# A fused scan block and Hadamard feed-forward: four changes at once, in the statistics, the resident weights, the order of projection steps and the last butterfly stage

## What was changed

- Statistics of the second normalisation of a chunk (`f`): VectorE computes them in slot 29 and not 25, GpSimd's part moves from state 14 to state 15, ScalarE's application from slot 29 to 31.
- Six weight tiles (`ft` 2 to 7) get buffers of their own for the last two chunks, in memory that the scan has left. They are loaded in the pass of chunk 14's feed-forward and read for both chunks; the other tiles stay in the two-buffer ring.
- The 16 steps of the first two pairs of the hidden projection are dealt out otherwise over slots 0 to 3: none in slot 0, eight in slot 1 (five before and three after the transposes of h), three in slot 2, five in slot 3; before 2, 6, 2, 6.
- The fourth butterfly stage (stride 8) is left to TensorE, which adds or subtracts two tiles in PSUM: two steps for each of the 16 tiles of W_down and not one. In the start, VectorE takes 400 and not 384 of the 512 columns, GpSimd's first product and the statistics of chunk 1 change places, delta of chunk 0 gets its softplus straight from PSUM, and `da0` is computed only for chunks that carry a state over.

```diff
+    KEPT = range(2, 8)
+    kept_ug, kept_wd = {}, {}
+    with ExitStack() as once:
+        once.enter_context(nc.sbuf_tensor("tail_pad0", [P, 8 * KT * T + 7 * T + 3 * TB * DM + TB * DI + DT * DM], F32))
+        for place, i in enumerate((4, 5, None, 1, 2, 0, 3)):
+            if i is None:
+                once.enter_context(nc.sbuf_tensor("tail_pad1", [P, DT, T], F32))
+            else:
+                kept_ug[i] = once.enter_context(nc.sbuf_tensor(f"kept_ug{i}", [P, 4, KT, P], F32R))
+                kept_wd[i] = once.enter_context(nc.sbuf_tensor(f"kept_wd{i}", [P, 2, DM], F32R))
...
+        conv = {0: sb("conv0", [P, DT, T])}
+        delta[0] = sb("delta0", [P, DT, T])
+        u = sb("u", [P, DT, T])
...
+        def kept(no):
+
+            j, ft = divmod(no, HT)
+            return ft - KEPT.start if j >= NCH - 2 and ft in KEPT else None
+
+        RINGED = [no for no in range(NCH * HT) if kept(no) is None]
+        RING_NO = {no: i for i, no in enumerate(RINGED)}
+
+        def ug_tile(no):
+            return wug[RING_NO[no] % 2] if kept(no) is None else kept_ug[kept(no)]
+
+        def wd_tile(no):
+            return wd[RING_NO[no] % 2] if kept(no) is None else kept_wd[kept(no)]
...
-        PE_HID = {0: (0, range(0, 2)), 1: (0, range(2, 8)), 2: (1, range(0, 2)), 3: (1, range(2, 8)),
+        PE_HID = {0: (0, range(0, 5)), 1: (0, range(5, 8)), 2: (1, range(0, 3)), 3: (1, range(3, 8)),
...
-        steps_of = lambda o: 1 if GROUPS[o // KT][0] == "down" else KT
-        HAD_EVAC[0, 0] += [2]
+        steps_of = lambda o: 2 if GROUPS[o // KT][0] == "down" else KT
+        HAD_EVAC[0, 0] += [1, 2]
...
-                room = (1 + k % 2 if k < 11 else 4 if k < 16 else 2) if c == 0 else 2
+                room = (2 + 2 * (k % 2) if k < 11 else 4 if k < 16 else 2) if c == 0 else 2
...
-        DVE_COLS = 384
+        DVE_COLS = 400
+        TURNED = 14
...
-            tiles = slice(0, TILES) if i is None else slice(TILES // 2 * i, TILES // 2 * (i + 1))
-            src, dst = (w_down, pong) if stride in (1, 4) else (pong, w_down)
+            tiles = slice(TILES // 2 * i, TILES // 2 * (i + 1))
+            src, dst = (w_down, pong) if stride == 2 else (pong, w_down)
...
+            def free_kept(i):
+
+                wait_first(sp, y_gated, NCH - 1, sp_passed)
+                if i in (1, 2, 3):
+                    wait_first(sp, scan_done, NQ * NST * NCH, sp_passed)
+                if i in (4, 5):
+                    wait_first(sp, h_turned, TB * NST * NCH, sp_passed)
+
             def load_ug(j, ft):
                 no = j * HT + ft
-                if no >= 2:
-                    wait_first(sp, ug_mm, no - 1, sp_passed)
+                if kept(no) is not None:
+                    if j == NCH - 2:
+                        free_kept(kept(no))
+                        sp.dma_start(kept_ug[kept(no)][:, :, :, :].bitcast(F32), scratch_ug[ft, :, :, :].rearrange("p s (k m) -> p s k m", k=KT)
+                                     ).then_inc(ug_kept[kept(no)], 16)
+                    return
+                i = RING_NO[no]
+                if i >= 2:
+                    wait_first(sp, ug_mm, RINGED[i - 2] + 1, sp_passed)
                 if no == 0:
                     for part in ("r_hi", "r_lo"):
                         wait_first(sp, had_stored[part], 16 * SETS.count("r"), sp_passed)
-                sp.dma_start(wug[no % 2][:, :, :, :].bitcast(F32), scratch_ug[ft, :, :, :].rearrange("p s (k m) -> p s k m", k=KT)).then_inc(ug_in[no % 2], 16)
+                sp.dma_start(wug[i % 2][:, :, :, :].bitcast(F32), scratch_ug[ft, :, :, :].rearrange("p s (k m) -> p s k m", k=KT)).then_inc(ug_in[i % 2], 16)
...
+                if kept(no) is None:
+                    pe.wait_ge(ug_in[RING_NO[no] % 2], 16 * (RING_NO[no] // 2 + 1))
+                else:
+                    pe.wait_ge(ug_kept[kept(no)], 16)
...
-                    src, last, minus = w_down[:, KT * GROUPS[g][1] + r, :], True, 0
+                    tile = KT * GROUPS[g][1] + r
+                    src, last, minus = w_down[:, tile % (TILES // 2) + TILES // 2 * i, :], i == 1, tile // (TILES // 2) * i
...
-                    if front is not None:
-                        in_proj("hid", front, *PE_HID[0])
                     return
                 if k == 1:
                     if ff is not None:
                         turn_f(ff)
                     if front is not None:
-                        in_proj("hid", front, *PE_HID[1])
+                        in_proj("hid", front, *PE_HID[0])
                     if back is not None:
                         turn_h(back, NST - 1, 1)
+                    if front is not None:
+                        in_proj("hid", front, *PE_HID[1])
...
+                    e = act.activation(delta[j % 2][:, dt, :], dt_bank(j, pair)[:, a, :], ACT.Identity if j else ACT.Softplus, bias=b_dt[:, dt:dt + 1])
...
+                if restarts(j):
+                    return
+                act.wait_ge(da0_raw, decay_no(j))
...
+                if c == 0 and k == 0:
+                    normalise("x", xb, xb, 1, xn_done)
...
-                if k == 29 and back is not None:
+                if k == 31 and back is not None:
...
-                softplus(0)
-                normalise("x", xb, xb, 1, xn_done)
                 act.wait_ge(setup_d, 2)
-                first_decay(0)
...
+                if k == 29 and back is not None:
+                    f_stats(back)
...
-                if k == 25 and back is not None:
-                    f_stats(back)
...
-                for i, stride in enumerate((1, 2, 4)):
-                    butterfly(dve, 1, stride, mine, turned_dve, 8 + 2 * i)
+                butterfly(dve, 1, 1, mine, turned_dve, 8)
+                butterfly(dve, 1, 2, mine, turned_dve, 10)
                 dve.wait_ge(had_setup, 5)
-                for o in range(2):
-                    had_low(o)
+                had_low(0)
+                butterfly(dve, 1, 4, mine, turned_dve, 12)
                 dve.wait_ge(m_evac, M_NO["dt", 0, 2] + 1)
                 for t in da:
                     dve.memset(t[:, :, 0:1], 0.0).then_inc(da_zeroed, 1)
-                butterfly(dve, None, 8, mine, turned_dve, 14)
...
-                    if n == 14:
+                    if n == 15:
...
-                    if i == 0:
-                        moments("x", 1)
-                butterfly(pool, None, 8, theirs, turned_pool, 14)
+                first_product(0, 0)
+                moments("x", 1)
                 pool.wait_ge(m_filled, M_NO["conv", 0, 3] + 1)
                 halo(1)
-                decay0(0)
-                first_product(0, 0)
```

More of the change, by code:

```diff
@@ L111, in fused_block @@
         tap = [sb(f"tap{i}", [P, HALO, T]) for i in range(2)]
-        conv = [sb(f"conv{i}", [P, DT, T]) for i in range(2)]
-        delta[0] = sb("delta0", [P, DT, T])
-        u = sb("u", [P, DT, T])
+        conv[1] = sb("conv1", [P, DT, T])
         dt_rows = sb("dt_rows", [P, TB, DTR])
@@ L134, in fused_block @@
         w_piece = [sem(f"w_piece{i}") for i in range(RING)]
+        ug_kept, wd_kept = ([sem(f"{name}_kept{i}") for i in range(len(KEPT))] for name in ("ug", "wd"))
         ug_in = [sem("ug_in0"), sem("ug_in1")]; wd_in = [sem("wd_in0"), sem("wd_in1")]
@@ L224, in save_no, with decay_no @@
             return NST * sum(saves(i) for i in range(c)) + n + 1
+        def decay_no(c):
+            return sum(not restarts(i) for i in range(c + 1))
         def inject_no(c, part):
@@ L309, in scale_down @@
             eng.wait_ge(wscale_in, 16)
-            eng.tensor_tensor(w_down[:, tiles, cols], w_down[:, tiles, cols],
+            eng.tensor_tensor(pong[:, tiles, cols], pong[:, tiles, cols],
                               wscale[:, :, cols].broadcast_to([P, TILES // 2, cols.stop - cols.start]), ALU.mult).then_inc(done, 1)
         def butterfly(eng, i, stride, cols, done, count):
-            tiles = slice(0, TILES) if i is None else slice(TILES // 2 * i, TILES // 2 * (i + 1))
-            src, dst = (w_down, pong) if stride in (1, 4) else (pong, w_down)
+            tiles = slice(TILES // 2 * i, TILES // 2 * (i + 1))
+            src, dst = (w_down, pong) if stride == 2 else (pong, w_down)
             (s0, s1), (d0, d1) = ([t[:, tiles, cols].rearrange("p (g two s) m -> p g two s m", two=2, s=stride)[:, :, a, :, :] for a in range(2)]
@@ L355, in load_ug @@
                         wait_first(sp, had_stored[part], 16 * SETS.count("r"), sp_passed)
-                sp.dma_start(wug[no % 2][:, :, :, :].bitcast(F32), scratch_ug[ft, :, :, :].rearrange("p s (k m) -> p s k m", k=KT)).then_inc(ug_in[no % 2], 16)
+                sp.dma_start(wug[i % 2][:, :, :, :].bitcast(F32), scratch_ug[ft, :, :, :].rearrange("p s (k m) -> p s k m", k=KT)).then_inc(ug_in[i % 2], 16)
             def load_wd(j, ft):
                 no = j * HT + ft
-                if no >= 2:
-                    wait_first(sp, down_mm, no - 1, sp_passed)
```

(71 more changed lines are left out.)

## What the kernel has to compute

```python
# x: 4 x 1024 x 512, float32
x = x + layernorm(mixer(layernorm(x)))
x = x + layernorm(ffn(layernorm(x)))

def mixer(x):                       # D_INNER 1024, N 16 states, DT_RANK 128
    hidden, gate = split(x @ W_in + b_in)
    conv_out = silu(causal_depthwise_conv(hidden, 4 taps) + b)
    dt_in, B, C = split(conv_out @ W_x, [128, 16, 16])
    delta = softplus(dt_in @ W_dt + b_dt)
    # over time t, for every channel d and state n:
    h = exp(delta * A) * h + (delta * conv_out) * B[t]
    y = (h * C[t]).sum(n) + conv_out * d_param
    return (y * silu(gate)) @ W_out + b_out

def ffn(x):                         # HIDDEN 512, INTER 2048
    x = fwht(x * SU_ug) / 64
    x = silu(x @ W_gate.T * (Ws_gate * 64)) * (x @ W_up.T * (Ws_up * 64))
    x = fwht(x * SU_dp) / 64
    return x @ W_down.T * (Wscale_dp * 64)
```

## Where the time went without the edit

| what | value |
|---|---|
| median of 3 runs | 2741.78 us (2740.13 to 2745.38) |
| the profiled execution's own time | 2735.64 us, span 2733.8 us |
| TensorE matmul / weight load busy | 2573.2 us (94%) / 2183.2 us (80%) |
| VectorE busy | 2244.2 us (82%) |
| ScalarE busy | 1821.4 us (67%) |
| GpSimd busy | 2059.0 us (75%) |
| moved by DMA | 573.85 MB, mean 210 GB/s |
| chain that ended last | PE 72%, DVE 11%, ACT 6%, issue 4%, DMA 3% |
| granted TensorE clock | 0.991 of full speed |

### One profiled run, no edit

How to read it: one execution, slowest core, us unless ns; L and a number is a source line. 1 busy time by engine, 2 the same in 40 slices (tenths; PEclk the granted TensorE clock), 3 DMA queues, 4 the chain that set the end, 5 groups by cost and what they waited for, 6 DMA issues and landing times.

```text
span 2733.8 us, 46264 instructions
## 1 busy us (share of the span) xinstructions
PE 2573.2 (94%) x16016; PEld 2183.2 (80%) x16016; DVE 2244.2 (82%) x2569; ACT 1821.4 (67%) x3944; POOL 2059.0 (75%) x1698
## 2 busy tenths in 40 slices
PE   7698989999999999999999999999999999989987
PEld 6466568889888888888888888888888888878776
DVE  7897888898888888898888889898888888899321
ACT  4676677677677777677667767777667767755221
POOL 6776778788787979788787979888787979776221
PEclk9899999999999999999999999999999999999999
DMA  5654146656666665656666665656666655656686
GB/s 176 218 185 163 68 166 208 224 205 224 213 217 219 215 213 202 234 202 226 216 217 214 221 210 201 236 197 228 217 221 212 218 203 201 217 190 222 223 317 237
DMA packets 166921, 573.85 MB, mean 210 GB/s; under 512 B 17440, under 2 KB 19872, under 8 KB 133920
## 3 DMA queue, kind: packets, MB, share of 16 engines
q1 hardware_dynamic: 166688, 570.88, 59.8%
HBM read 536.74 MB, written 34.08 MB: 209 GB/s over the span
## 4 chain that ended last, share of the span: by engine, by line
PE 72%; DVE 11%; ACT 6%; issue 4%; DMA 3%; POOL 0%; POOLq 0%; DVEq 0%; ACTq 0%; SPq 0%
PE pF L648 20%; PE hT L558 13%; PE pM L576 12%; PE pD L661 9%; PE pM L628 8%; DVE h L1070 5%; DVE acc L1083 4%; PE pM L598 2%; DMA wug<-scratch_ug 2%; PE pD L681 2%; ACT decay L889 1%; PE decay L648 1%; PE hT L550 1%; ACT delta L871 1%; ACT L889 1%
## 5 line engine op out<-in xcount | busy, mean ns | idle before, releaser
L1070 DVE TENSOR_TENSOR_SCAN h<-decay,dbx 128x512 f32<-128x512 f32 x1024 | 1202.5, 1207 | 101.8 <-ACT decay L889 88.4
L1236 POOL TENSOR_TENSOR dbx<-u,bb 128x2048 f32<-128x2048 f32 (+1 forms) x272 | 1177.0, 4328 | 40.7 <-DVE h L1070 38.9
L889 ACT ACTIVATE decay<-delta,a_neg 128x255 f32<-128x255 f32 x2048 | 877.1, 468 | 357.2 <-DVE h L1070 351.0
L648 PE MATMUL pF<-fxT_hi,wug 128*128 128x256 f32 x3840 | 752.9, 289 | 9.6 <-DMA wug<-scratch_ug 7.4
L1083 DVE SCALAR_TENSOR_TENSOR acc<-hT,bcT,acc 128x1024 f32<-128x1024 f32 x480 | 610.0, 1271 | 141.7 <-PE hT L558 139.0
L648 PEld LDWEIGHTS pF<-fxT_hi,wug 128*128 128x128 f32 x3840 | 618.2, 193 | 13.9 <-DMA wug<-scratch_ug 11.4
L558 PEld LDWEIGHTS hT<-ident,h 128*128 128x128 f32 x4096 | 471.5, 141 | 175.8 <-issue 121.3
L558 PE MATMUL hT<-ident,h 128*128 128x128 f32 x4096 | 534.0, 273 | 57.2 <-DVE acc L1083 44.4
L648 PE MATMUL pF<-fxT_lo,wug 128*128 128x256 f32 x1920 | 544.9, 284 | 0.0
L576 PE MATMUL pM<-xnT,w_in 128*128 128x256 f32 x2016 | 482.4, 382 | 24.9 <-issue 13.7
L1299 POOL TENSOR_TENSOR prod_lo<-prod,prod_hi 128x256 fp32r<-128x256 f32 x256 | 187.1, 731 | 321.4 <-ACT prod_hi L920 321.0
(11 more groups left out here) (154 smaller groups left out, 2621.6 us busy)
## 6 DMA issues: line engine op xcount, KB each, us to landing
wug<-scratch_ug SPq DMA_DIRECT2D x256, 1024.0 KB, 4.8
wd<-scratch_wd SPq DMA_DIRECT2D x256, 512.0 KB, 3.7
w_in<-in_W_in SPq DMA_DIRECT2D x252, 256.0 KB, 2.9
bb<-scratch_bc SPq DMA_DIRECT2D x128, 256.0 KB, 4.8
xb<-in_hidden_states SPq DMA_DIRECT2D x16, 512.0 KB, 5.4
xr<-in_hidden_states SPq DMA_DIRECT2D x16, 512.0 KB, 5.6
out<-xr SPq DMA_DIRECT2D x16, 512.0 KB, 3.8
had_down<-in_W_down SPq DMA_DIRECT2D x2, 2048.0 KB, 12.4
```

Of the source, the lines that this page charges most:

```text
L648: mm = pe.matmul(gate_up_bank(no)[:, which, :], wug[no % 2][:, 2 * which + a, kt, :], fxT[b][:, kt, :], start=(kt == 0 and i == 0), stop=( ...
L889: e = act.activation(da[q % 2][:, i, 1:], delta[c % 2][:, dt, 1:], ACT.Exp, scale=a_neg[:, dt, n:n + 1])
L1070: dve.tensor_tensor_scan(row(h[n % 2][:, tiles, :]), row(da[q % 2][:, :, :]), row(dbx[n % 2][:, tiles, :]), 0.0, ALU.mult, ALU.add).then_i ...
L1236: pool.tensor_tensor(dbx[n % 2][:, tiles, :], u[:, tiles, :], rows, ALU.mult).then_inc(done if restarts(c) else prod_done, 1)
```

## Forecast, written ahead of the run

Passes were taken as bound mostly by TensorE's program order, with some 27 us at each end through VectorE and ScalarE. Terms 24 + 11 + 9 + 10 = 54 us, about 50 kept: 2692 us, range 2670 to 2719.

## Measured

The edit saved 1.8% of the run time.

The changed kernel takes 2690.5 us (median of 4, 2689.41 to 2692.81) against 2740.95 us for the kernel before (median of 4, 2739.14 to 2745.38). The ratio is 0.9822, with a 95% interval of 0.9804 to 0.9840: 50.4 us less, and between 44 and 54 us by the interval. The predicted 2692 us lies 1.5 us away. The total came out right and two of its four terms did not.

What follows compares the result with a forecast made beforehand.

Steps and rivals of the forecast that it cites:

- The statistics: End of each pass: moving f's statistics off the chain to slot 29 saves about 1.6 us in 15 passes, 24 us.
- The fear that the normalisation: Slot 1 of every pass: late normalisation of f costs TensorE's turn 4 us; with a held-up start, about 2750 us.
- The other dealing: Before y's turning: three hidden-projection steps of 0.2 us fill a 1.30 us wait, about 0.8 us in 14 passes, 11 us.
- The start: Before the first scan: without the fourth butterfly stage it starts near 69 us; after TensorE's extra 7 us, net 9 us.
- The resident tiles: Last chunk's waits for wug: six resident and two ring tiles save 8 x 1.3, about 10 us; later ones stay DMA-bound.
- a second chain: Possibly close behind the first chain; for it the 54 us sum was cut to about 50.

## Review

### Why the prediction was right in its total, and wrong in two of its terms

The main cause of the gain is that each pass over a chunk got shorter, from 154.1 to 151.0 us. Two parts of the change did that, and they add up: with the later statistics alone a pass takes 152.6 us (1.45 us less), with the other dealing of projection steps alone 152.4 us (1.66 us less), with both 3.1 us less. In their traces the start of pass 14 comes 18.9 and 18.4 us sooner; in whole times they are worth 19.4 and 16.6 us, each measured alone. The resident tiles alone give 9.25 us, the new start alone nothing (ratio 1.0008, 0.9999 to 1.0018). The four add up to 43 us, against 50 measured for the change (44 to 54 by its interval).

**The statistics, forecast at 24 us (1.6 us in 15 passes): right in mechanism, measured 19.4 us (15 to 24).** At the end of each pass the chain of waits left TensorE for 27.4 us. It ran through VectorE, where the statistics and their aggregations pushed a scan back by 1.50 us, and then through ScalarE's softplus. With the statistics at a place where VectorE waits for ScalarE, that stretch took 25.96 us in the changed kernel. The gain is real although the softplus is still the later part of the chain, because VectorE frees the buffer that ScalarE's exponentials need. The fear that the normalisation, now two slots later, would hold TensorE in slot 1 did not come true: the transposes of f stand in the chain directly behind a matmul block (1142.10 us, no wait).

**The other dealing, forecast at 11 us: the term was mis-sized, it measured 16.6 us (13 to 22).** The prediction put three steps of 0.2 us under one wait for VectorE and called that 0.8 us a pass; three of them make 0.6. In the chain of waits one matmul block reads "x10" and 2.16 us for five steps: one float32 matmul stands in the trace as two instructions of 0.216 us, so a step is 0.43 us. And it was four steps under two waits. TensorE had idled 1.47 us ahead of the first turning of y and 0.51 us ahead of the second; with this part alone 0.17 us and nothing were left. Four steps are 1.7 us a pass, and the marks of the passes give 1.66.

**The start, forecast at 9 us net: this step failed.** The first scan did start 12.5 us earlier, at 71.17 and not 83.68 us (forecast: 69). But pass 3 of the changed kernel began only 2.6 us earlier, some of which the other parts had gained, and its second pass began at 229.31 us, 3.2 us later than before. With the new start alone pass 3 began 4.5 us earlier, and the whole time shows no gain. The prediction booked 16 extra steps at 0.43 us, 7 us, in a stretch where TensorE "partly waits". It mis-sized the step in the same way as above: a Hadamard step of 128x512 is two instructions and 0.86 us, so 13.8 us were added. And it put them beside the path, whereas in the first slots of the first pass the chain of waits runs through them. With the second of the two steps left out for each of the 16 tiles, the second pass began 9.2 us sooner than in the changed kernel (220.08 us), pass 3 9.7 us sooner. A smaller part was TensorE's order of work: its first instruction in slot 0 is the turning of chunk 1, which waited for ScalarE until 74.30 us. With chunk 1's statistics put ahead of the first product it ran at 69.66 us, the second pass began at 225.01 us, 4.3 us sooner, and pass 3 2.7 us sooner; in the whole time this does not show (ratio 0.9831, 0.9814 to 0.9847, against 0.9822). Between the first scan and the second pass 12.5 + 3.2 = 15.7 us were lost, and the two gains make 13.5; they were not measured together, and 2.3 us of this mark is what two kernels with the same start differ by.

**The resident tiles, forecast at 10 us: right, measured 9.25 us (7 to 14).** TensorE's waits for weight tiles in the last 150 us fell from 14.6 to 6.7 us with this part alone. In the last chunk of the changed kernel the tiles up to the ninth follow each other at 4.26 us, as the forecast had it, and the last ring tiles still wait for DMA. The forecast put the whole gain into the last chunk; of the 8.8 us that the trace shows from pass 14 on, 1.8 us came while chunk 14's feed-forward ran.

So the total fell within 1.5 us of the forecast although one term missed by 9 us and another by 6 us the other way. Both misses have the same mistake in them: a matmul was priced as one of its two instructions. The closeness is in good part chance. The four terms summed to 54, of which 4 us were taken off for a second chain that no row showed, and the four parts measured alone add up to 43 us and not to the 50 that were forecast and came.

The sum of the parts is 7 us short of the whole, and the traces show where. Up to the start of pass 14 the statistics, the dealing, the start and the resident tiles alone are 18.9, 18.4, 4.5 and 0.0 us ahead of the kernel before, 41.7 together, and the change is 36.6 us ahead. From there to the end they take 507.0, 509.7, 510.0 and 495.6 us, and the kernel before 504.4: together 4.7 us longer, where the change is 8.4 us shorter. So the shortfall lies in this last stretch, though the first three parts do not touch the loads there. Most of it is TensorE's clock and not the loads. For the same 2918 matmul instructions TensorE was busy 452.5 us in the kernel before, and 455.3, 457.6 and 456.9 us with the statistics, the dealing or the start alone, while the granted clock was 0.98 and then 0.97 of full speed; its waits for weight tiles were 14.6 us, and 15.5, 17.0 and 15.7 us. The trace of the kernel before, 5.3 us under its median, seems to be a short sample of this stretch, which is not shown. Why the clock differed stays open.

### What to carry to other kernels

Before a step is priced, count how many instructions of the trace it is: the "x" of a row divided by the loop's count tells it, and here a factor of two hid in both a gain and a cost. A transfer of work from one engine to another is worth its price only as long as the receiving engine stays off the chain after the move; ask for the slots that follow, not for those that end. An engine that works in its program's order can be given useful steps right behind the operation whose reader it must wait for: moving four steps of 0.43 us under two waits, which had left TensorE idle for 1.47 and 0.51 us, gave 1.66 us in every pass, with no work removed. And a part's gain is better read from marks in the trace as well as from the whole time: a stretch that no edit touched differed by up to 5.6 us between traces here.

### What was not expected of the hardware

Small GpSimd operations were slow at one place where VectorE worked on two operands in SBUF. The power of [128x2] statistics took 3.69 us in the kernel before, beside VectorE's products and butterflies ahead of the first scan, and 0.70 us in the changed kernel, where VectorE ran a scan with one of its operands in PSUM. In the later chunks of the kernel before it took 0.70 us too. The timelines, first the kernel before (the first row is VectorE's), then the changed one:

```profile
44.49 3.34 DVE L310 TENSOR_TENSOR had_down<-had_down,had_wscale 128x3072 f32<-128x3072 f32 x1
...
44.70 3.69 POOL L1192 TENSOR_TENSOR rstd_x<-veps_x,half 128x2 f32<-128x2 f32 x1
48.48 1.21 POOL L1194 TENSOR_TENSOR mrs_x<-mv_x,rstd_x 128x2 f32<-128x2 f32 x1
```

```profile
71.33 0.70 POOL L1252 TENSOR_TENSOR rstd_x<-veps_x,half 128x2 f32<-128x2 f32 x1
72.11 0.19 POOL L1254 TENSOR_TENSOR mrs_x<-mv_x,rstd_x 128x2 f32<-128x2 f32 x1
```

The Trainium skill, "Trainium Architecture — The Big Picture", section "What this means for kernel authors", says that VectorE and GpSimd share a port pair and that "it's an exclusive lock (not a bandwidth split)"; these rows agree, though no run here took the lock apart from other causes.

The clock was lower around TensorE's gap at the start. From 60 to 100 us it was granted 0.79 and then 0.78 of full speed in the kernel before, where TensorE had stood idle for 13.7 us, and 0.80 and then 0.94 in the changed kernel, whose longest idle time there was 4.6 us; from 100 to 120 us it was 1.00 in both. The two levels are 1.2 and 2.4 GHz, so these are mixtures of both. The same section of the Trainium skill has TensorE at 1.2 or 2.4 GHz by its recent activity, and the rows agree. With the other dealing alone and with the resident tiles alone, two kernels whose work ahead of the first scan is that of the kernel before, the granted clock from 120 to 140 us was 0.74 where the kernel before had 0.91, and the second pass began 1.3 and 2.3 us later: marks of single traces in the first passes are uncertain by an amount of that kind.
